# TensorE's and ScalarE's parts of the front's stages, one step later than VectorE's

## The chip, the cores and the metric

The kernel runs on one core of a Trainium2 chip. The metric is the device time of one execution in microseconds (us). A core has five engines with an instruction stream each: TensorE (PE in the profile), VectorE (DVE), ScalarE (ACT), GpSimd (POOL) and SyncE (SP, which only issues DMAs here). Every stream is in order, and the streams meet through semaphores.

## The reference, cut to what matters

```python
h = _L0_tok_ref(x, emb_2, emb_3, emb_4)             # hashed n-gram embeddings, 128 sequences x 128 tokens x 64
h = h + _L0_attn_ref(_layernorm(h), ...)            # attention, one head
h = h + _L0_ffn_ref(_layernorm(h), route_id, ...)   # routed feed-forward, 2 layers, 16 experts
h = h + _L1_attn_ref(_layernorm(h), ...)            # linear attention over channels, norm, gelu MLP
h = h + _L1_ffn_ref(_layernorm(h), ...)             # product keys: 8 heads, top 16 of 64 x 64 pairs,
                                                    # keys and values of these rows, causal attention, Wo
```

In the last block each token and head takes the top 16 of its 64 similarities on either side, the best 16 of their pair sums, and a softmax over these weights rows of a table of 4096 per head.

## The kernel before, in words

Two sequences make a group, so there are 64 groups. The program is a software pipeline over them: `body(i)` has 64 steps `t`, and every engine runs the same list of steps over its own part of the work. In one `body(i)` four groups are in work at different depths:

- **the front** of group i + 2 (embeddings, attention, experts, second attention, MLP, product queries): 27 stages, 0 to 26. Stage k stood in step t = 2k on all engines. Its functions are called `front` on ScalarE, VectorE and TensorE. The similarities (`key_sims`, `sims_copied`) follow in steps 55 to 60.
- **the selection** of group i + 1 on VectorE (`select`, 8 units of 8 steps; units 0, 2, 4, 6 are "dense" heads, units 1, 3, 5, 7 "gathered" heads with three passes over 128x800 each in their slots 5 and 6), and the codes of a dense head (`codes`, slots 6, 7, 8, 9, 11 and 12 of each 16 steps, with a DMA round trip of `z` and of `pieces` through DRAM).
- **the weighted sums**: dense heads on TensorE (`dense_pairs`, `dense_sum`), every step, with VectorE's `bars_for` in every even step for the two tiles that follow, and ScalarE's exp (`dense`, L686) between; gathered heads by 128 row gathers on GpSimd (L494), scaled on ScalarE (L706) and summed on TensorE (L1389, steps 4 and 5 of each 8).
- **the back** of group i (`back`, `scores`): one of 16 attentions per 4 steps, handed in turn from TensorE (scores, L1410 to L1412) to ScalarE (`v_rows`), VectorE (`b_neg`, L1052), ScalarE (`b_probs`, L728), TensorE (L1420), ScalarE, TensorE (L1424) and VectorE (L1067).

The order on an engine is written by hand. Within a step TensorE runs codes (L1332 in slot 6, L1340 in slot 7), back (L1420 or L1424), the pair tiles of the step (L1353, L1355), the dense sum of the tile before (L1366), scores, weighted sum, and the front last. ScalarE runs codes, back, the exp of the tile (L686), copies (L540), select, the scaling (L706), and the front last. VectorE runs the front first, except stages 1, 8, 14, 21 and 25 (`LATE_FRONT`, the second half of a layer norm, which waits for ScalarE's root), then the selection, the back, codes and bars. So L1353 occurs once in each step of TensorE and L686 once in each step of ScalarE, and VectorE's L897 once in each even step: by them a trace can be cut into steps.

The handovers of the front that the prediction speaks of:

- A layer norm: VectorE's `moments` (stages 0, 7, 13, 20, 24), ScalarE's `layer_root` in the same stage, VectorE's `normalize` (xn, L816) one stage on, TensorE's `transpose_norm` (L1190) and ScalarE's copy in the same stage.
- TensorE's scores (L1214, stage 3) to VectorE's row maximum (L837, stage 4); TensorE's last expert matmuls (L1246 and L1247, stage 12) to VectorE's h (L854, stage 13); TensorE's mix (L1263 and L1264, stage 16) to VectorE's maximum (L861, stage 17); TensorE's L1276 (stage 19) to VectorE's x (L872, stage 20).

In slot 6 of each 16 steps TensorE's L1332 overwrites a bank that the weighted sum of the slot before has just filled, so it waits until ScalarE has copied it (kvT, L540):

```python
if stage == 6:
    copied = sums_before(g, d)
    if some(copied):
        pe.wait_ge(kv_copied, copied)
```

And a new back attention starts its scores only when the one two before it has been added up on VectorE:

```python
if some(n - 1):
    pe.wait_ge(y_added, n - 1)
```

Of the kernel before, what the change touches and what calls it, by code (L numbers as in the profile page):

```python
# [111 lines left out]
def tower(nc, x, emb2, emb3, emb4, attn_w, wi_aug, route, wr, br, ws, bs, wo_ffn, bo, qkv_aug, norm_gb,  # L112
          fc1_aug, fc2, bfc2, wq_pk, pk_keys, wq_t, wo, tables_t, const, stage, out):
    ctx = ExitStack()
    with ctx:
# [422 lines left out]
        def _(act):  # L538
# [213 lines left out]
            def body(i):  # L752
                for t in range(STEPS):
                    u, j = t // UNIT_STEPS, t % UNIT_STEPS
                    if valid(i + 1):
                        d, stage = t // 16, t % 16
                        if stage in (6, 7, 9):
                            codes(i + 1, d, stage)
                    if isinstance(i, int) and i == -2:
                        fold_copy(t)  # L760
                    for lag in (4, 0):
                        g, b, stage = back_at(i, t, lag)
                        if valid(g):
                            back(g, b, stage)
                    g, d, k = dense_at(i, t)
                    if valid(g):
                        dense(g, d, k)
                    g, d, k = dense_at(i, t - TILES)
                    if k == 0 and valid(g):
                        dense_copy(g, d)  # L770
                    g, q, r = scale_at(i, t - UNIT_STEPS)
                    if r == 1 and valid(g):
                        sum_copy(g, q)
                    if j == 4 and valid(i + 1):
                        select(i + 1, u)
                    g, q, r = scale_at(i, t)
                    if valid(g):
                        scalings(g, q, r)
                    if valid(i + 2):
                        if t % 2 == 0 and t // 2 <= 26:  # L780
                            front(i + 2, t // 2)
                        if t in SIMS_COPIED_AT:
                            sims_copied(i + 2, SIMS_COPIED_AT.index(t))
# [399 lines left out]
        def _(pe):  # L1183
# [266 lines left out]
            def body(i):  # L1450
                if isinstance(i, int) and i == -1:
                    pe.wait_ge(fold_copied, CHUNKS * CHUNK // BANK_TILES)
                for t in range(STEPS):
                    if valid(i + 1):
                        codes(i + 1, t // 16, t % 16)
                    if isinstance(i, int) and i == -2:
                        fold_tiles(t)
                    for lag in (4, 0):
                        g, b, stage = back_at(i, t, lag)
                        if valid(g):  # L1460
                            back(g, b, stage)
                    g, d, k = dense_at(i, t)
                    if valid(g):
                        dense_pairs(g, d, k)
                    g, d, k = dense_at(i, t - 1)
                    if valid(g):
                        dense_sum(g, d, k)
                    if t % BACK_STEPS == 0 and valid(i):
                        scores(i, t // BACK_STEPS)
                    g, q, r = scale_at(i, t - UNIT_STEPS)  # L1470
                    if r < 2 and valid(g):
                        weighted_sum(g, q, r)
                    if valid(i + 2):
                        if t % 2 == 0 and t // 2 <= 26:
                            front(i + 2, t // 2)
                        if t in SIMS_AT:
                            key_sims(i + 2, SIMS_AT.index(t))

            iterations(pe, body)


# [37 lines left out]
```

## Time and profile before

| | |
|---|---|
| time, median of 2 runs | 12146.55 us (12139.67 to 12153.43) |
| the profiled execution's own time | 12134.57 us |
| its span, first to last instruction | 12132.8 us |
| one body of 64 steps in the steady part (6262.58 to 6449.37) | 186.79 us |
| bodies in which front, selection and back all run (i = 0 to 61) | 62 |
| mean granted TensorE clock | 0.920 |

Times in the rows count from the start of the span. The body that is read closely runs from 6262.58 (its first L1353) to 6449.37. A row of the timeline gives start, duration, engine, line, operation, what is written and read, and in brackets how long the engine was idle just before and what ended that.

### The profile page before, as it was taken

The page shows a single profiled execution, that of the slowest core. Times are in us where ns is not written, and L with a number is a line of the kernel's source. Part 1 is how long each engine was busy: PE and PEld are TensorE (multiplying, and loading weights), DVE is VectorE, ACT ScalarE, POOL GpSimd, SP SyncE. Part 2 cuts the span into 40 slices and gives each one's busy share as a digit, 9 for nine tenths or more (in the row PEclk, how much of TensorE's full clock was granted, in tenths as well). Part 3 has the DMA queues.
Part 4 walks back from the last instruction along what each step waited for, and adds up shares of the span by engine and source line. Part 5 has one row for each costly group of instructions (what it writes and reads, how often), then busy time and mean ns, then how long its engine had stood idle before and what let it go on. Part 6 is the DMA issues. An engine that isn't in the chain of part 4 may idle for free.

```text
span 12132.8 us, 264230 instructions
## 1 busy us (share of the span) xinstructions
PE 9773.6 (81%) x52099; PEld 7113.9 (59%) x52099; DVE 9267.8 (76%) x45115; ACT 7292.5 (60%) x23169; POOL 9035.6 (74%) x8651
## 2 busy tenths in 40 slices
PE   6878788888787888888878888888788888787887
PEld 4555555555565555555655555556555555555555
DVE  5777777777777777777777777777777777777776
ACT  4656566566665666665656565656566665665665
POOL 3777777777777777777777777777777777777776
PEclk8999999999999999999999999999999999999998
DMA  5444444444444444444444444444444444444443
GB/s 162 112 111 109 112 109 114 107 115 108 113 110 113 111 111 110 111 110 111 111 112 110 111 111 111 110 111 110 111 107 112 109 113 108 113 110 112 109 113 93
DMA packets 1333107, 1353.92 MB, mean 112 GB/s; under 512 B 277592, under 2 KB 1157180, under 8 KB 1296636
## 3 DMA queue, kind: packets, MB, share of 16 engines
q1 hardware_dynamic: 1053836, 777.94, 25.6%
q0 software_dynamic: 277744, 558.79, 19.0%
q8 instruction: 571, 9.36, 0.3%
q14 instruction: 956, 7.83, 0.2%
HBM read 1249.56 MB, written 86.13 MB: 110 GB/s over the span
## 4 chain that ended last, share of the span: by engine, by line
DVE 36%; PE 36%; issue 12%; DVEq 8%; ACT 3%; POOL 2%; DMA 2%; ACTq 0%; SPq 0%; POOLq 0%
PE dense_ps L1366 13%; DVE tile_store L1038 5%; DVE onehot L978 4%; DVE onehot L975 4%; PE pair_ps L1353 4%; PE kv_ps L1389 4%; PE pair_ps L1355 3%; DVE tile_store L1033 3%; DVE bars L897 2%; DVEq L974 2%; POOL rows L494 2%; DVE pairs L941 2%; PE turn_ps L1411 2%; DVE pos L924 1%; DVE pos L913 1%
## 5 line engine op out<-in xcount | busy, mean ns | idle before, releaser
L494 POOL DMA_INDIRECT rows<-folded_dram,row_index x8192 | 8576.5, 1047 | 2826.4 <-issue 2722.3
L1366 PE MATMUL dense_ps<-pair_weight,table 128*128 128x256 f32 x16384 | 4627.8, 408 | 2.5 <-ACT pair_weight L686 2.4
L1366 PEld LDWEIGHTS dense_ps<-pair_weight,table 128*128 128x128 f32 x16384 | 3030.2, 206 | 386.8 <-issue 12.0
L686 ACT ACTIVATE pair_weight<-pair_ps 128x512 f32<-128x512 f32 x4096 | 2443.6, 597 | 1180.8 <-PE pair_ps L1355 1133.0
L706 ACT ACTIVATE rows<-rows,weight 128x128 f32<-128x128 f32 x8192 | 2812.1, 395 | 87.3 <-DMA rows<-folded_dram,row_index 78.6
L1353 PE MATMUL pair_ps<-bars,barred 128*128 128x512 bf16 x4096 | 1675.3, 409 | 359.5 <-DVE bars L897 315.8
L1355 PE MATMUL pair_ps<-tile_store,sel 96*128 96x256 bf16 x8192 | 1692.2, 290 | 0.0
L897 DVE TENSOR_TENSOR bars<-rankB,countB 128x1024 bf16<-128x1024 bf16 x2048 | 1403.8, 685 | 46.2 <-PE pair_ps L1355 11.2
L1355 PEld LDWEIGHTS pair_ps<-tile_store,sel 96*128 96x128 bf16 x8192 | 849.5, 104 | 655.3 <-issue 142.6
L1420 PE MATMUL turn_ps<-C,b_probs 128*128 128x128 f32 x1024 | 327.5, 320 | 1047.2 <-ACT b_probs L728 1029.0
L1389 PE MATMUL kv_ps<-C,rows 128*128 128x128 f32 x8192 | 1066.7, 273 | 0.0
L1389 PEld LDWEIGHTS kv_ps<-C,rows 128*128 128x128 f32 x8192 | 922.2, 141 | 52.1
L728 ACT ACTIVATE b_probs<-turn_ps,b_neg 128x128 f32<-128x128 f32 x1024 | 371.8, 363 | 941.8 <-DVE b_neg L1052 941.8
L1420 PEld LDWEIGHTS turn_ps<-C,b_probs 128*128 128x128 f32 x1024 | 155.0, 151 | 1291.8 <-issue 1231.1
L1353 PEld LDWEIGHTS pair_ps<-bars,barred 128*128 128x128 bf16 x4096 | 441.6, 108 | 598.1 <-issue 463.2
L1038 DVE TENSOR_TENSOR tile_store<-tile_store 128x2048 int16<-128x2048 int16 (+3 forms) x1024 | 674.8, 659 | 100.1 <-issue 27.3
L1052 DVE TENSOR_REDUCE b_neg<-turn_ps 128x1 f32<-128x128 f32 x1024 | 290.8, 284 | 514.9 <-ACT v_rows L540 506.5
L1411 PE MATMUL turn_ps<-kvT,x4T_cur 64*128 64x128 f32 x2048 | 560.1, 358 | 0.0
L494 POOL DMA_INDIRECT emb<-in_emb,index_cur x390 | 397.5, 1019 | 206.5 <-issue 118.2
L975 DVE TENSOR_TENSOR onehot<-best_pos,C 128x800 f32<-128x800 uint32 x512 | 508.0, 992 | 44.0
L1067 DVE SCALAR_TENSOR_TENSOR y_sum<-turn_ps,b_rsum,y_sum 128x64 f32<-128x64 f32 x768 | 217.9, 284 | 423.2 <-PE turn_ps L1424 295.4
L978 DVE TENSOR_TENSOR onehot<-onehot,pairs 128x800 f32<-128x800 f32 x512 | 511.1, 998 | 38.1
(203 smaller groups left out, 14591.3 us busy)
## 6 DMA issues: line engine op xcount, KB each, us to landing
tile_store<-z_dram SPq DMA_DIRECT2D x512, 512.0 KB
tile_store<-piece_dram SPq DMA_DIRECT2D x2048, 96.0 KB
rows<-folded_dram,row_index POOLq DMA_INDIRECT x8192
rankB<-code_dram SPq DMA_DIRECT2D x2048, 64.0 KB
countB<-code_dram SPq DMA_DIRECT2D x2048, 32.0 KB
piece_dram<-pieces SPq DMA_DIRECT2D x256, 192.0 KB
rows<-in_tables_t SPq DMA_DIRECT2D x16, 1024.0 KB, 5.9
code_dram<-code SPq DMA_DIRECT2D x256, 64.0 KB, 1.6
```

Of the source, the lines that this page charges most:

```text
L494: return nc.gpsimd.indirect_dma_start(out=dst, out_offset=None, in_=table, in_offset=bass.IndirectOffsetOnAxis(ap=index, axis=0))
L686: nc.scalar.activation(pair_weight[:, k % 2, :], pair_ps[k % 2][:, :], ACT.Exp).then_inc(pair_weight_ready, 1)
L706: last = nc.scalar.activation(rows[:, q % RING, k, :], rows[:, q % RING, k, :], ACT.Copy, scale=weight[:, h, s, k:k + 1])
L897: v.tensor_tensor(bars[:, k // 2 % 2, :, :], rankB[d % 2][:, jb:jb + 4, :], countB[d % 2][:, k // 4:k // 4 + 1, :].broadcast_to([128, 4, C ...
L975: v.tensor_tensor(onehot[:, :, :], best_pos[:, s, :].unsqueeze(2).broadcast_to(shape), iota.unsqueeze(1).broadcast_to(shape), ALU.is_equal)
L978: v.tensor_tensor(onehot[:, :, :], onehot[:, :, :], pairs[:, s, 1, :].unsqueeze(1).broadcast_to(shape), ALU.mult)
L1038: v.tensor_tensor(distance[d % 2][:, 0:width, :], distance[d % 2][:, 0:width, :], distance[d % 2][:, width:2 * width, :], ALU.min)
L1353: mm(ps[:, :], barred[:, :], bars[:, k // 2 % 2, 2 * (k % 2):2 * (k % 2) + 2, :].rearrange("p a t -> p (a t)"), start=True, stop=False)
L1355: last = mm(ps[:, COLS * jh:COLS * (jh + 1)], sel[:, jh, :], tiles[d % 2][:, k, :], start=False, stop=(jh == 1))
L1366: last = mm(dense_ps[:, 0:COLS], table[:, d, 2 * k + jh, :], pair_weight[:, k % 2, COLS * jh:COLS * (jh + 1)], start=(k == 0 and jh == 0), ...
L1389: last = mm(sum_ps, rows[:, q % RING, k, :], ident, start=(k == 0), stop=(k == TOP - 1), is_transpose=True)
L1411: mm(score_ps[p], x4T_cur[:, TOK * s:TOK * (s + 1)], kvT[0:DIM, h, s, :], start=True, stop=False)
```

## The change

In the odd step 2k + 1, and no longer in step 2k, ScalarE and TensorE run their part of front stage k. VectorE keeps its part of stage k in step 2k, and its list is the same word for word. The similarities stay in steps 55 to 60 on both engines.

```diff
@@ the body of ScalarE
                     if valid(i + 2):
-                        if t % 2 == 0 and t // 2 <= 26:
+                        if t % 2 == 1 and t // 2 <= 26:
                             front(i + 2, t // 2)
                         if t in SIMS_COPIED_AT:
                             sims_copied(i + 2, SIMS_COPIED_AT.index(t))
@@ the body of TensorE
                     if valid(i + 2):
-                        if t % 2 == 0 and t // 2 <= 26:
+                        if t % 2 == 1 and t // 2 <= 26:
                             front(i + 2, t // 2)
                         if t in SIMS_AT:
                             key_sims(i + 2, SIMS_AT.index(t))
```

TensorE, inside the loop, steps 20 to 22: L1240 is the front's stage 10, L1389 the weighted sum, L1332 the transpose of the codes that opens step 22.

```order
 L1383 REGISTER_ALU
+L1389 MATMUL kv_ps<-C,rows 128x128 x8
+L1353 MATMUL pair_ps<-bars,barred 128x512
+L1355 MATMUL pair_ps<-tile_store,sel 128x256 x2
+L1363 REGISTER_ALU
+L1366 MATMUL dense_ps<-pair_weight,table 128x256 x2
+L1386 ISA
 L1389 MATMUL kv_ps<-C,rows 128x128 x8
 L1238 ISA
 L1240 MATMUL front_b<-scratch,expert_w 128x256
```

The pairs, the dense sum and the second weighted sum of step 21 now stand ahead of stage 10, which stands between that weighted sum and L1332.

TensorE, inside the loop, steps 24 and 25: L1246 and L1247 are the front's stage 12, L1424 the back's matmul that opens step 26.

```order
 L1412 MATMUL turn_ps<-causal,ident_bf 128x128
+L1353 MATMUL pair_ps<-bars,barred 128x512
+L1355 MATMUL pair_ps<-tile_store,sel 128x256 x2
+L1363 ISA
+L1366 MATMUL dense_ps<-pair_weight,table 128x256 x2
 L1243 REGISTER_ALU
 L1246 MATMUL front_a<-wo_ffn_sb,scratch 128x64
```

Stage 12 now follows the pairs and the dense sum of step 25, which stood behind it.

ScalarE, inside the loop, steps 34 and 35, before the change: L605 is the front's stage 17 (the exp of the mix), L728 the back's exp.

```order
L706 ACTIVATE rows<-rows,weight 128x128 x2
L605 ACTIVATE mix,rowsum<-front_a,rowmax 64x64 x2
L728 ACTIVATE b_probs,b_sum<-turn_ps,b_neg 128x128
L684 REGISTER_ALU
L686 ACTIVATE pair_weight<-pair_ps 128x512
L706 ACTIVATE rows<-rows,weight 128x128 x2
```

The same place with the change:

```order
L706 ACTIVATE rows<-rows,weight 128x128 x2
L728 ACTIVATE b_probs,b_sum<-turn_ps,b_neg 128x128
L684 REGISTER_ALU
L686 ACTIVATE pair_weight<-pair_ps 128x512
L706 ACTIVATE rows<-rows,weight 128x128 x2
L605 ACTIVATE mix,rowsum<-front_a,rowmax 64x64 x2
```

The exp of the mix has gone behind the back's exp, the tile's exp and the scaling of step 35.

## Rows read from the trace of the kernel before

**Rows 1.** The page, busy time of each engine, and the last chain by engine.
```profile
PE 9773.6 (81%) x52099; PEld 7113.9 (59%) x52099; DVE 9267.8 (76%) x45115; ACT 7292.5 (60%) x23169; POOL 9035.6 (74%) x8651
...
DVE 36%; PE 36%; issue 12%; DVEq 8%; ACT 3%; POOL 2%; DMA 2%; ACTq 0%; SPq 0%; POOLq 0%
```

**Rows 2.** Busy time by window, one body: PE, PEld, DVE, ACT, POOL, clock, DMA.
```profile
6262.58:6449.37 186.79, 150.16 (x813) 109.31 (x813) 145.15 (x709) 114.84 (x367) 143.18 (x138) 0.94 0.45 112
```

**Rows 3.** Who waited for whom, whole span: us in total, times, longest.
```profile
PE front_a L1190 <- DVE xn L816: 392.3, 190, 23.5
...
PE kv_ps L1332 <- ACT kvT L540: 240.4, 254, 5.4
...
DVE x L872 <- PE front_a L1276: 91.9, 55, 3.6
```

**Rows 4.** Timeline of TensorE, steps 2 to 7.
```profile
6273.46 0.61 PE L1190 MATMUL front_a<-C,xn 128*64 128x128 f32 x2 [2.15 <-DVE xn L816]
...
6276.54 0.38 PE L1353 MATMUL pair_ps<-bars,barred 128*128 128x512 bf16 x1
...
6284.29 0.38 PE L1332 MATMUL kv_ps<-C,z 128*32 128x128 f32 x2 [0.94 <-ACT kvT L540]
...
6286.07 0.71 PE L1214 MATMUL front_a<-scratch 64*128 64x128 f32 x4
...
6286.99 0.38 PE L1353 MATMUL pair_ps<-bars,barred 128*128 128x512 bf16 x1
```

**Rows 5.** Timeline of VectorE, steps 2 to 9.
```profile
6273.43 0.68 DVE L897 TENSOR_TENSOR bars<-rankB,countB 128x1024 bf16<-128x1024 bf16 x1
...
6275.78 0.28 DVE L1067 SCALAR_TENSOR_TENSOR out_sb<-turn_ps,b_rsum,y_sum 128x64 f32<-128x64 f32 x1 [0.21 <-issue]
...
6286.94 0.42 DVE L837 TENSOR_REDUCE rowmax<-front_a 128x2 f32<-128x256 f32 x1 [1.65 <-PE front_a L1214]
...
6293.16 0.43 DVE L1029 TENSOR_TENSOR pieces<-resid,pieces 128x256 bf16<-128x256 f32 x1 [0.92 <-ACT pieces L540]
```

**Rows 6.** Timeline of TensorE and VectorE, steps 21 to 26.
```profile
6326.75 0.60 PE L1240 MATMUL front_b<-scratch,expert_w 128*128 128x256 f32 x2
...
6330.47 0.38 PE L1332 MATMUL kv_ps<-C,z 128*32 128x128 f32 x2 [0.94 <-ACT kvT L540]
...
6338.46 0.39 PE L1353 MATMUL pair_ps<-bars,barred 128*128 128x512 bf16 x1
...
6338.68 0.29 DVE L854 TENSOR_TENSOR h<-h,front_a 128x128 f32<-128x128 f32 x1
...
6339.94 0.38 PE L1353 MATMUL pair_ps<-bars,barred 128*128 128x512 bf16 x1
```

**Rows 7.** Timeline of VectorE and TensorE, steps 33 to 40.
```profile
6363.69 0.26 DVE L861 TENSOR_REDUCE rowmax<-front_a 64x2 f32<-64x128 f32 x1
...
6375.32 0.28 DVE L1067 SCALAR_TENSOR_TENSOR y_sum<-turn_ps,b_rsum,y_sum 128x64 f32<-128x64 f32 x1 [2.12 <-PE turn_ps L1424]
...
6376.40 0.66 PE L1276 MATMUL front_a<-mixT,scratch 64*128 64x64 f32 x4
...
6377.20 0.29 DVE L872 TENSOR_TENSOR x<-x,front_a 128x128 f32<-128x128 f32 x1 [1.59 <-PE front_a L1276]
```

**Rows 8.** Timeline of TensorE and VectorE, steps 50 to 57.
```profile
6411.20 0.38 PE L1190 MATMUL front_a<-C,xn 128*64 128x128 f32 x2 [2.20 <-DVE xn L816]
...
6413.48 0.28 DVE L1067 SCALAR_TENSOR_TENSOR y_sum<-turn_ps,b_rsum,y_sum 128x64 f32<-128x64 f32 x1 [0.21 <-issue]
...
6414.17 0.27 PE L1410 MATMUL turn_ps<-C,kvT 128*128 128x128 f32 x1
...
6428.81 0.43 DVE L1029 TENSOR_TENSOR pieces<-resid,pieces 128x256 bf16<-128x256 f32 x1 [1.76 <-ACT pieces L540]
```

**Rows 9.** One gather of GpSimd; and the window behind the wait of rows 4.
```profile
6404.77 0.94 POOL L494 DMA_INDIRECT rows<-folded_dram,row_index  x1 [0.30 <-issue]
...
6273.10:6276.40 3.30, 2.94 (x9) 2.09 (x10) 2.76 (x16) 1.90 (x6) 2.42 (x3) 0.50 0.21 55
```

## The prediction

> **What bounds the kernel now.** I read the page first. No engine is full: TensorE is busy 81% of the span and VectorE 76%, and the last chain gives 36% to each of the two [rows 1]. That is the sign of two engines that take turns. The busy times of one body say the same: 150.16 us of TensorE and 145.15 us of VectorE in 186.79 us [rows 2]. The turns show when the timeline is cut into steps. Every 16 steps hold one dense and one gathered head. In slots 9 to 15 VectorE has the heavy passes and falls behind, and TensorE waits for it. In slots 1 to 8 VectorE has little, catches up, and waits for results of TensorE and ScalarE. So a body is four quarters, and each hands over twice: VectorE to TensorE early, TensorE (often through ScalarE) to VectorE around slots 6 to 10. What counts for the time is how far the second handover moves, because VectorE is busy without a wait worth naming from there to the next quarter.
>
> The list of waits shows what the change aims at: TensorE's L1190 waits 392.3 us in 190 cases for xn, three in most bodies [rows 3]. One step later xn is there. It also shows what the change may hurt: VectorE waits for TensorE's results of the front, 91.9 us in 55 cases for L1276 alone [rows 3], and these results come one step later.
>
> **The change, handover by handover.** Nothing is added or removed. VectorE's list, GpSimd's gathers and SyncE's queue stay as they are, and no DMA is issued by a moved part. Where an engine is never short of work, the order inside a pair of steps does not move its place at the next even step. So a moved piece counts in three ways only: a wait that it no longer has, a wait that it fills, and a result that comes later. VectorE to ScalarE and TensorE gains a step of slack, ScalarE and TensorE to VectorE loses one. A step of TensorE with nothing but tiles is 6339.94 - 6338.46 = 1.48 us long [rows 6].
>
> *Quarter 1 (steps 0 to 15).* L1190 waits 2.15 us for xn, and step 4 starts at 6276.54 [rows 4]. Without that wait the next bound is VectorE's bars, done at 6273.43 + 0.68 = 6274.11 [rows 5]; the back's exp on ScalarE comes slightly after, so I put step 4 at 6274.3, 2.2 us earlier. The scores of step 4 then meet the sum out_sb, done at 6275.78 + 0.28 = 6276.06 [rows 5], some 0.6 us after TensorE would be ready: 1.6 us remain. In step 6 L1332 waits 0.94 us for ScalarE's kvT [rows 4]. Now stage 2 stands in that gap and is longer than it, so the wait is gone: 2.5 us. L1214 moves behind L1340 and a step of tiles. Until now L1340 stood behind L1214 and L1353 started at 6286.99, 0.92 us after L1214's start of 6286.07 [rows 4], of which 0.64 is L1214 itself; so L1214 goes back by 0.28 + 1.48 = 1.76 us and, with 2.5 gained, starts at about 6285.3, 0.75 us earlier. VectorE's rowmax, which waited for it to the end [rows 5], gains these 0.75 us. The 0.92 us that VectorE then waited for ScalarE's pieces [rows 5] go too, since stage 4's exp no longer stands ahead of that copy on ScalarE. Together -1.6 us. Bounds: -2.5 (if rowmax were not held) and 0 (if the scores or a clock step eat the gain).
>
> *Quarter 2 (16 to 31).* Here L1190 did not wait, and TensorE starts from the back's exp as before. L1240 lasts 0.60 us, some 0.43 of it before the next instruction starts (an estimate from these rows), and L1332 waits 0.94 [rows 6]. The copy that L1332 waits for comes no sooner against the weighted sum, so the short L1240, moved into the gap, saves its own 0.43 us and not 0.94. I add 0.2 us (an estimate) for L1420, whose exp is no longer behind a relu on ScalarE. But L1246 and L1247 now come behind the tiles of step 25. VectorE's h began at 6338.68, right as they ended [rows 6]: it now begins 1.48 - 0.65 = 0.8 us later. VectorE is on the path from there. **+0.8 us.** Bounds: 0 and +1.5.
>
> *Quarter 3 (32 to 47).* The mix L1264 ends a step later, so VectorE's maximum at 6363.69 starts up to 1.48 us later (I take 1.2), and mixn after it. That is covered: VectorE later waits 2.12 us for L1424 [rows 7]. If this cover were gone it would cost up to 1.2. L1332's wait shrinks by the short L1270, put at 0.3, and 0.2 more is won at L1420 as in quarter 2: 0.5 together. L1276 goes behind L1340 and the tiles of step 39, 1.76 us as above, and x had waited 1.59 us for it already [rows 7]: 1.76 - 0.5, **+1.2 us.** Bounds: 0 and +3.0. In step 42 L1190's wait for xn goes, but step 44 meets VectorE's bars and the back's exp at once, so nothing is gained there. The same holds for stage 22: ScalarE's copy for L1424 gets ahead of the gelu and its table loads, and then TensorE meets the bars.
>
> *Quarter 4 (48 to 63).* L1190 waits 2.20 us and the scores start at 6414.17 [rows 8]. Without the wait they start when y_sum is done, 6413.48 + 0.28 = 6413.76 plus some 0.15 for the handover: 0.3 us gained of 2.20. L1332's wait (240.4 us over 254, 0.95 each [rows 3]) is filled by the long stage 26: 1.3 us. On ScalarE the two copies of stage 26 now stand ahead of the codes, which takes back 0.4, an estimate from two copies of 0.5 us or so less the gap that they fill. VectorE waits 1.76 us for pieces [rows 8], so the rest reaches it: **-0.95 us.** Bounds: -1.35 and 0.
>
> The sum is -1.6 + 0.8 + 1.2 - 0.95 = -0.55 us in a body, 34 us in 62 bodies. Made against the profiled execution this is 12134.6 - 34 = 12100.6. That execution was 12.0 us under the median of the runs, so the forecast of the median is 12112 us.
>
> Behind the wait of quarter 1 TensorE's granted clock was 0.50, its lower level of 1.2 GHz, for the 3.30 us of the window, in which it was busy 2.94 us [rows 9]. My sum gives nothing for it, since step 4 would meet the bars and then y. The Trainium skill (TensorE: Matmul & The Clock Gate, HAM oscillation — how this bites in real kernels) prices such a stretch at half its length. By that rule an estimate is 1.7 us for each that disappears, and some 100 us less over 62 bodies if each saved one on the path. The trace agrees on the slow stretch, but places it ahead of VectorE's bound.
>
> **The rivals.**
> *A, the results don't hold VectorE up* (late h and x are covered, gains stay): -1.6 - 0.95 is -2.55 us a body, 12146.6 - 158 = 11988. For it: L1190's waits are the larger number. Against it: x waited already, and h had no slack at all [rows 6, 7].
> *B, every wait for xn turns into time:* 392.3 us less would be 11754. GpSimd stands against it. Each gather has 0.30 us of issue before it [rows 9], so in the body 143.18 + 138 x 0.30 = 184.6 of 186.79 us are taken [rows 2], and 2.2 us are spare, 136 us over 62 bodies. Over the span it is 9035.6 + 8651 x 0.30 = 11631 us [rows 1]. So B ends at 12010 by the one and not under 11631 by the other; I put it at 11850, near the price of the waits.
> *C, slower: TensorE's results reach VectorE one step late where it already stands waiting.* Place: rowmax in step 8, h in 26, x in 40. Price without gains upstream: 1.76 - 0.92 (the pieces wait absorbs that much) + 1.48 + 1.76 = 4.1 us a body, 253 us, 12400. It decides where TensorE isn't earlier by the 2.5, 0.65 and 0.5 us that I gave it. In part (half of it, 12270) it needs only one of the gains to fail.
> *D, the turns reset each quarter and nothing moves:* 12146. For it: both ends of each quarter are set by VectorE's unchanged list.
>
> **How the numbers follow.** My sum and its neighbourhood (12060 to 12170, which holds D): 0.60, 0.12 of it D. A: 0.15. B: 0.03. C: 0.22, of which 0.04 for its full price. The range 12000 to 12240 takes in A's upper part and C's lower half, that is -2.35 and +1.5 us a body, and leaves some 2 in 10 outside. A measurement tells about 2% (243 us, 3.9 us a body) from no change. Only B is that much faster, 0.03, and only C in full that much slower, 0.04.
>
> **What would show it right or wrong.** Right: L1190's waits for xn nearly gone from the list of waits; L1332's gone in steps 6 and 54 and halved in 22 and 38; VectorE's wait for L1276 larger, and new waits of h for L1247 and of the mix's maximum for L1264; rowmax still waiting for L1214. Quarters 1 and 4 shorter by 1.6 and 1, quarters 2 and 3 longer by about 1 each. Wrong: a body shorter by more than 2 us (A, and then VectorE's waits for L1247 and L1276 are short), or longer by more than 1.5 us (C, where VectorE's waits have grown in all three places and TensorE stands no earlier at L1332).

## The result, and the profile after

The changed kernel takes 11986.3 us (median of 2 runs, 11980.15 to 11992.44) where the kernel before takes 12146.55: ratio 0.988 with the interval 0.985 to 0.990. That is 160 us less, 2.6 us in a body, where 34 us were forecast. It is 14 us below the low end of the range. The profiled execution took 11992.44 us.

The page first: busy time of each engine, and by engine the chain that ended last. They answer to [rows 1].

```profile
PE 9719.6 (81%) x52099; PEld 7097.4 (59%) x52099; DVE 9222.6 (77%) x45115; ACT 7235.8 (60%) x23169; POOL 9152.4 (76%) x8651
...
DVE 28%; POOL 26%; PE 19%; issue 16%; DVEq 7%; DMA 2%; ACT 1%; SPq 0%; POOLq 0%; ACTq 0%
```

GpSimd (POOL) had 2% of the chain and has 26%, and TensorE fell from 36% to 19%. GpSimd's busy time went up by 117 us, though it runs the same gathers. The waits say the same (who waited for whom, us in total, times, longest), and they answer to [rows 3]:

```profile
POOL rows L494 <- issue: 2469.8, 8103, 0.3
...
ACT rows L706 <- DMA rows<-folded_dram,row_index: 813.7, 259, 8.6
...
DVE rowmax L837 <- PE front_a L1214: 208.2, 64, 8.6
...
DVE x L872 <- PE front_a L1276: 201.8, 64, 4.8
PE kv_ps L1332 <- ACT kvT L540: 185.4, 184, 5.0
...
PE front_a L1190 <- DVE xn L816: 167.6, 133, 24.3
...
DVE h L854 <- PE front_a L1247: 105.3, 64, 14.4
...
DVE rowmax L861 <- PE front_a L1264: 96.1, 59, 9.4
```

Five rows of the same view of the kernel before that did not stand ahead of the prediction:

```profile
POOL rows L494 <- issue: 2722.3, 8129, 5.1
...
DVE rowmax L837 <- PE front_a L1214: 112.3, 63, 7.8
...
ACT rows L706 <- DMA rows<-folded_dram,row_index: 78.6, 17, 8.2
...
DVE h L854 <- PE front_a L1247: 15.6, 2, 15.3
DVE rowmax L861 <- PE front_a L1264: 15.3, 17, 7.8
```

Read together: VectorE now waits for TensorE's late results in every body, 611.4 us at the four places (208.2 + 201.8 + 105.3 + 96.1) where it was 235.1. L1190's waits fell by 225 us; of the 167.6 that are left, 70.0 are stage 21's, in step 43. L1332's, cut into steps, are gone in step 6 (58.5 us to 0.4), fell in steps 22 and 38 (59.9 to 36.2, 55.4 to 49.2) and grew in step 54 (66.7 to 99.5). And ScalarE stands 813.7 us before L706 for gathered rows, ten times as long as before. The longest gap of issue before a gather was 5.1 us and is now 0.3: GpSimd takes its gathers one right behind the other.

The handovers of one body of the changed kernel (first L1353 at 6200.94), to be held against [rows 4, 5, 7]:

```profile
6212.49 0.38 PE L1190 MATMUL front_a<-C,xn 128*64 128x128 f32 x2
...
6212.95 0.38 PE L1353 MATMUL pair_ps<-bars,barred 128*128 128x512 bf16 x1
...
6220.23 0.38 PE L1332 MATMUL kv_ps<-C,z 128*32 128x128 f32 x2
...
6223.53 0.71 PE L1214 MATMUL front_a<-scratch 64*128 64x128 f32 x4
...
6224.40 0.42 DVE L837 TENSOR_REDUCE rowmax<-front_a 128x2 f32<-128x256 f32 x1 [3.17 <-PE front_a L1214]
...
6313.56 0.29 DVE L872 TENSOR_TENSOR x<-x,front_a 128x128 f32<-128x128 f32 x1 [3.11 <-PE front_a L1276]
```

In quarter 1 of this body L1190 and L1332 have no wait any more. Counted from the body's first L1353, step 4 starts at 12.01 us (13.96 before), L1332 at 19.29 (21.71), L1214 at 22.59 (23.49) and rowmax at 23.46 (24.36). So early in quarter 1 the chain of the prediction is there link by link: 1.95, 2.42, 0.90 and 0.90 us, where it had 2.2, 2.5, 0.75 and 0.75. VectorE's x waits 3.11 us for L1276, where it waited 1.59 [rows 7].

Over 57 bodies (i = 3 to 59), busy time by window, first of before, then of after (columns as in [rows 2]):

```profile
860.03:11499.91 10639.88, 8628.76 (x45943) 6264.33 (x45943) 8238.90 (x40130) 6462.07 (x20578) 8045.55 (x7692) 0.92 0.45 111
```

```profile
855.13:11355.94 10500.81, 8574.77 (x45944) 6248.20 (x45943) 8197.27 (x40129) 6411.25 (x20578) 8155.08 (x7697) 0.93 0.46 112
```

A body is 10639.88 / 57 = 186.66 us before and 184.22 after. With 0.305 us of issue before each of GpSimd's instructions (2469.8 / 8103, above), GpSimd has 8045.55 + 7692 x 0.305 = 10392 of 10640 us taken before, and 8155.08 + 7697 x 0.305 = 10503 of 10501 after. GpSimd is full. Before, nearly all its spare time, 4.15 us a body of 4.4, lay in one place, in step 30 (worked out from all records of L494).

The next table cuts these bodies at ScalarE's L686 of steps 0, 16, 32 and 48. It is worked out from all records of L686 and of the granted clock, for each kernel with its own 57 bodies; each figure is the mean in us. The experiments below refer to it.

| kernel | Q1 | Q2 | Q3 | Q4 | body | at the lower clock |
|---|---|---|---|---|---|---|
| before | 51.52 | 45.12 | 45.30 | 44.72 | 186.66 | 28.5 |
| after | 49.21 | 44.28 | 45.41 | 45.33 | 184.22 | 25.9 |
| e4 before, 14 gathers | 51.31 | 45.29 | 44.72 | 44.79 | 186.11 | 27.7 |
| e3 after, 14 gathers | 48.95 | 44.36 | 45.34 | 43.15 | 181.81 | 23.9 |
| e1 stages 1, 8, 14, 21, 25 | 49.69 | 43.72 | 44.86 | 44.80 | 183.07 | 21.5 |
| e2 stages 2, 10, 18, 26 | 50.11 | 44.96 | 45.42 | 43.53 | 184.02 | 30.2 |
| e7 both sets | 48.47 | 43.39 | 43.92 | 47.35 | 183.13 | 25.9 |
| e14 both sets, 14 gathers | 48.42 | 43.30 | 44.32 | 43.56 | 179.60 | 22.4 |
| e10 after, results back | 48.16 | 43.03 | 44.23 | 47.70 | 183.12 | 29.2 |
| e9 stage 1 | 49.76 | 45.49 | 44.80 | 44.63 | 184.68 | 23.3 |
| e8 stage 8 | 51.61 | 43.89 | 46.34 | 44.71 | 186.54 | 29.1 |
| e13 stage 8 as plain matmuls | 51.46 | 45.60 | 44.73 | 44.77 | 186.55 | 28.0 |
| e16 stage 16 | 51.37 | 44.81 | 44.35 | 44.68 | 185.21 | 25.6 |
| e15 stages 8, 16 | 51.30 | 43.62 | 44.36 | 45.07 | 184.34 | 25.2 |
| e6 ScalarE only | 50.92 | 45.00 | 44.85 | 44.21 | 184.98 | 34.1 |
| e5 TensorE only | 53.89 | 49.45 | 50.57 | 48.63 | 202.55 | 41.4 |
| e11 before, waits filled | 51.39 | 44.73 | 42.87 | 46.88 | 185.87 | 16.9 |

### The profile page after: what moved, and what is told of

It is laid out like the page before. It is cut to its first block, busy times and chain, and to the rows that moved or that the text cites. A ratio compares the mean times of both kernels' runs of the same rounds, so it can differ in the third digit from the quotient of the medians.

```text
span 11990.6 us, 264230 instructions
## 1 busy us (share of the span) xinstructions
PE 9719.6 (81%) x52099; PEld 7097.4 (59%) x52099; DVE 9222.6 (77%) x45115; ACT 7235.8 (60%) x23169; POOL 9152.4 (76%) x8651
## 4 chain that ended last, share of the span: by engine, by line
DVE 28%; POOL 26%; PE 19%; issue 16%; DVEq 7%; DMA 2%; ACT 1%; SPq 0%; POOLq 0%; ACTq 0%
POOL rows L494 24%; PE dense_ps L1366 7%; DVE tile_store L1038 4%; DVE onehot L978 3%; DVE onehot L975 3%; POOL emb L494 2%; DVE tile_store L1033 2%; PE kv_ps L1389 2%; PE pair_ps L1353 2%; PE pair_ps L1355 2%; DVE bars L897 2%; DVE pairs L941 2%; DVEq L974 1%; DVE pos L924 1%; DMA rows<-folded_dram,row_index 1%
## 5 line engine op out<-in xcount | busy, mean ns | idle before, releaser
L494 POOL DMA_INDIRECT rows<-folded_dram,row_index x8192 | 8596.8, 1049 | 2569.2 <-issue 2469.8
L1366 PEld LDWEIGHTS dense_ps<-pair_weight,table 128*128 128x128 f32 x16384 | 3022.5, 206 | 542.2 <-issue 167.6
L706 ACT ACTIVATE rows<-rows,weight 128x128 f32<-128x128 f32 x8192 | 2818.3, 397 | 819.6 <-DMA rows<-folded_dram,row_index 813.7
L686 ACT ACTIVATE pair_weight<-pair_ps 128x512 f32<-128x512 f32 x4096 | 2436.4, 595 | 1213.3 <-PE pair_ps L1355 1173.9
L1353 PE MATMUL pair_ps<-bars,barred 128*128 128x512 bf16 x4096 | 1668.1, 407 | 466.5 <-DVE bars L897 460.5
L897 DVE TENSOR_TENSOR bars<-rankB,countB 128x1024 bf16<-128x1024 bf16 x2048 | 1404.6, 686 | 29.2 <-PE pair_ps L1355 9.6
L728 ACT ACTIVATE b_probs<-turn_ps,b_neg 128x128 f32<-128x128 f32 x1024 | 375.4, 367 | 1437.5 <-DVE b_neg L1052 1436.5
L1389 PE MATMUL kv_ps<-C,rows 128*128 128x128 f32 x8192 | 1066.4, 273 | 0.0
L1420 PE MATMUL turn_ps<-C,b_probs 128*128 128x128 f32 x1024 | 325.0, 317 | 839.0 <-ACT b_probs L728 831.0
L1389 PEld LDWEIGHTS kv_ps<-C,rows 128*128 128x128 f32 x8192 | 921.2, 141 | 52.1
L1353 PEld LDWEIGHTS pair_ps<-bars,barred 128*128 128x128 bf16 x4096 | 435.4, 106 | 637.2 <-issue 517.5
L1420 PEld LDWEIGHTS turn_ps<-C,b_probs 128*128 128x128 f32 x1024 | 150.3, 147 | 1019.7 <-issue 971.3
L1038 DVE TENSOR_TENSOR tile_store<-tile_store 128x2048 int16<-128x2048 int16 (+3 forms) x1024 | 674.9, 659 | 100.2 <-issue 27.3
L494 POOL DMA_INDIRECT emb<-in_emb,index_cur x390 | 485.0, 1243 | 209.0 <-issue 118.2
L1424 PE MATMUL turn_ps<-v_rows,b_probsT 128*128 128x64 f32 x2048 | 377.9, 266 | 231.4 <-ACT b_probsT L540 227.1
L981 DVE TENSOR_REDUCE row_index<-onehot 128x16 int32<-128x800 f32 x512 | 504.8, 986 | 41.1
```

The costliest lines, as they stand in the source:

```text
L494: return nc.gpsimd.indirect_dma_start(out=dst, out_offset=None, in_=table, in_offset=bass.IndirectOffsetOnAxis(ap=index, axis=0))
L686: nc.scalar.activation(pair_weight[:, k % 2, :], pair_ps[k % 2][:, :], ACT.Exp).then_inc(pair_weight_ready, 1)
L706: last = nc.scalar.activation(rows[:, q % RING, k, :], rows[:, q % RING, k, :], ACT.Copy, scale=weight[:, h, s, k:k + 1])
L897: v.tensor_tensor(bars[:, k // 2 % 2, :, :], rankB[d % 2][:, jb:jb + 4, :], countB[d % 2][:, k // 4:k // 4 + 1, :].broadcast_to([128, 4, C ...
L1038: v.tensor_tensor(distance[d % 2][:, 0:width, :], distance[d % 2][:, 0:width, :], distance[d % 2][:, width:2 * width, :], ALU.min)
L1353: mm(ps[:, :], barred[:, :], bars[:, k // 2 % 2, 2 * (k % 2):2 * (k % 2) + 2, :].rearrange("p a t -> p (a t)"), start=True, stop=False)
```

## The experiments

Ratios are to the kernel before, with their 95% intervals. The lines of most of these kernels lie one or two further down than in the rows of before.

### GpSimd with room: e4 and e3

Both kernels issue 14 of the 16 row gathers of each weighted sum, and wait for 14. The last two rows of each gathered sum are so not loaded anew; the scaling and the summing still run over 16.

```diff
+GATHERS = 14
-                for k in range(TOP):
+                for k in range(GATHERS):
                     gather(rows[:, q % RING, k, :], folded_dram, row_index[:, q // PAIR, q % PAIR, k:k + 1]).then_inc(rows_loaded[q % RING], 16)
...
-                    act.wait_ge(rows_loaded[q % RING], 16 * TOP * (g * (SUMS // RING) + q // RING + 1))
+                    act.wait_ge(rows_loaded[q % RING], 16 * GATHERS * (g * (SUMS // RING) + q // RING + 1))
```

e4 is the kernel before with this edit:

> The kernel before with 14 instead of 16 row gathers per weighted sum (the last two rows of each sum are stale). Theory G says that GpSimd had room before: 12146 within 20 us, and ScalarE's 78.6 us of waits for rows go. Rival (the gathers hold both kernels, by their traffic or otherwise): as much faster as the changed kernel gets with 14 gathers.

e3 is the changed kernel with it:

> The changed kernel with 14 instead of 16 row gathers per weighted sum (the last two rows of each sum are stale; everything else is computed as before), which takes 128 x 2 / 16 = 16 gathers of 1.25 us, 20 us, off GpSimd in a body. Theory G (GpSimd's gathers hold the changed kernel in the last quarter, where ScalarE waits 813.7 us for rows against 78.6 before): the quarter falls back by what it lost, 1 to 2.5 us a body, so 11840 to 11925 us. Rival (GpSimd is beside the path, the last quarter is late for the order on ScalarE alone): 11986 within 20 us, though ScalarE's waits for rows vanish.

Measured: e4 12061.8 us, 0.9951 [0.9934, 0.9968]; e3 11795.4 us, 0.973 [0.9714, 0.9746]. Both gained more than I expected: e4 is 67 us faster where I had put it within 20, so the gathers cost the kernel before a little too (0.55 us a body, in quarter 3), and e3 is below its range. GpSimd's full stretch is gone in e3; it now waits for VectorE's indices (from the list of waits of e3):

```profile
POOL rows L495 <- DVE row_index L982: 1442.0, 187, 70.6
```

So with room on GpSimd the change is worth 12061.8 - 11795.4 = 266 us, 4.3 us a body, and with 16 gathers 160. The difference is in quarter 4: 45.33 with 16 gathers and 43.15 with 14. GpSimd takes back 2.2 us there, and at most 0.3 in the others; in the kernel before, the same edit does nothing to quarter 4.

### Which stages bring it: e1, e2, e7, e14

e1 moves only the stages with a second half of a layer norm, those whose L1190 waits for xn. e2 moves only the stages that land in front of L1332's wait. e7 moves both sets. e14 is e7 with the 14 gathers of e3, and leaves out the same rows. The edit is the same in ScalarE's and in TensorE's body; that of e1:

```diff
+ACT_MOVED = (1, 8, 14, 21, 25)
+PE_MOVED = (1, 8, 14, 21, 25)
-                        if t % 2 == 0 and t // 2 <= 26:
+                        if t // 2 <= 26 and (t % 2 == 1) == (t // 2 in ACT_MOVED):
                             front(i + 2, t // 2)
```

> Only the five stages with the layer norm's transpose (1, 8, 14, 21, 25) run one step later on TensorE and ScalarE; all others as before. No result goes late to VectorE. My account of the change says: quarter 1 gains up to 1.6 us through the wait for xn, quarter 4 0.3, and the other quarters nothing: 12146 - 62 x 1.5, about 12050 (12020 to 12100). Rival (the gain of the change is made in the gap before L1332 and by ScalarE's order): 12130 to 12160.

> Only stages 2, 10, 18 and 26, which then stand in the gap before L1332, run one step later on TensorE and ScalarE. By the terms of my sum the gap is worth 0.94 + 0.43 + 0.3 + 1.06 less 0.4 us, 2.3 us a body, if nothing takes it back: 12146 - 145 = 12000 (11980 to 12060). Rival (the wait for xn makes the gain and this gap is beside the path): 12120 to 12160.

> The stages of the two former edits together (1, 2, 8, 10, 14, 18, 21, 25, 26) run one step later on TensorE and ScalarE; the rest stays in the even steps, among it every stage whose result goes straight to VectorE (3, 12, 16, 19). If the gains of the two edits add up (3.6 and 2.6 us a body), the body is 180.5 us and the time about 11760. If GpSimd's gathers hold the body at about 182 us, 11850 to 11880. If they overlap in one handover, no better than the better of the two, 11930.

> Stages 1, 2, 8, 10, 14, 18, 21, 25 and 26 one step later, with 14 instead of 16 row gathers per weighted sum (the last two rows of each sum are stale). If GpSimd alone held that order at 183.1 us a body, the gains of the two edits add up: 180 to 181 us a body, 11680 to 11770. If it is at 183 here too, something else holds it, 11900.

Measured: e1 11931.5 us, 0.9848 [0.9831, 0.9866]. e2 11982.7, 0.9888 [0.987, 0.9906]. e7 11924.1, 0.9835 [0.9817, 0.9852]. e14 11654.2, 0.9608 [0.9592, 0.9624]. Five stages of 27 bring more than the whole change (a body of 183.07 us against 184.22), and nine bring no more than the five (183.13). My terms made e1 too small: it is below its range of 12020 to 12100. e2 is in its range. e7 came out at the number that I had given to gains that overlap in one handover, but that isn't the reason. One row by window over the 57 bodies of e1 shows why its gain and e2's don't add up in e7:

```profile
848.64:11283.55 10434.91, 8423.16 (x45145) 6150.27 (x45943) 8227.14 (x40130) 6438.63 (x20577) 8088.80 (x7698) 0.94 0.47 113
```

8088.80 + 7698 x 0.305 = 10437 of 10435 us: GpSimd is full in e1 already, though the chain of its page names GpSimd for only 6% (33% in e7). With room they do add: e1 alone gains 3.59 us a body and e2 2.64, 6.23 together, and e14 gains 6.51 against e4 (186.11 - 179.60).

### Single stages: e9, e8, e16, e15

The same edit with only stage 1, only stage 8, only stage 16, and with 8 and 16.

> Only stage 1 runs one step later, so that TensorE doesn't wait for xn in step 2. By my account quarter 1 gets shorter by up to 1.6 us: 12129 - 100, 12030. If the clock's effect in quarter 2 hangs on quarter 1 (rival of the run before), quarter 2 gets shorter by 1.2 us too, and the time is about 11950.

> Only stage 8 (the transposes that TensorE ran in step 16, without having waited for xn) runs one step later. By my account on record it is worth nothing, 12129 within 12. Theory K (in quarter 2 the gain is TensorE's clock, which comes back sooner behind the long wait of step 16 when the transposes don't stand there): half-clock time in steps 16 and 17 falls by 2 to 3 us a body and the time by 1.2 us a body, to about 12050. Rival (the shorter half-clock time in quarter 2 comes from the shift of everything by quarter 1): no change in either.

> Stage 16 alone one step later. Theory R: the stretch of lower clock at step 32 (6.3 us in a mean body of the kernel before) is 2 us shorter, quarter 3 gains some 0.8 us less what the later mix costs VectorE (0 to 0.8): body 185.9 to 186.7, ratio 0.996 to 1.000. Rival T (the later mix reaches the end of the quarter, the clock does nothing): quarter 3 longer by 0.5 to 1.2 us, stretch as before, ratio 1.002 to 1.007.

> Stages 8 and 16 alone one step later on TensorE and ScalarE. With stage 8 alone the stretch of lower clock at step 16 became 2.3 us shorter and quarter 2 1.2 us, and quarter 3 gave 1.0 back, in a longer stretch at step 32. Theory R (a front stage that stands right behind the long wait of L1420 in steps 16 and 32 prolongs the stretch there, and taken away it does not): quarter 2 1.2 us shorter as with stage 8 alone, quarter 3 no longer given back, body 185.1 to 185.7, ratio 0.990 to 0.995. Rival S (what quarter 2 gains comes back as a longer stretch at step 32 whatever stands there): quarter 3 at 46.2 or more, body 186.4 or more, ratio 0.998 to 1.003.

Measured: e9 12007.5 us, 0.9896 [0.9878, 0.9913]. e8 12125.3, 0.999 [0.9981, 1.0]. e16 12057.6, 0.9933 [0.991, 0.9956]. e15 12000.4, 0.9886 [0.9862, 0.9909].

e9 is the wait of L1190 in step 2: quarter 1 is 1.76 us shorter, near the 1.6 that remained of this wait in my sum. Quarter 2 is 0.37 longer.

e8 and e16 move stages that had no wait for a late operand in front of them. Each shortens its quarter: stage 8 quarter 2 by 1.23 us, stage 16 quarter 3 by 0.95, though stage 16 makes the mix late. What happens can be seen where TensorE resumes after its long wait at L1420 in step 16. First the kernel before, a body whose quarters are near the mean, TensorE's timeline from the resumption, and windows of 2 us from there:

```profile
10617.14 0.45 PE L1420 MATMUL turn_ps<-C,b_probs 128*128 128x128 f32 x1 [6.05 <-ACT b_probs L728]
...
10621.02 0.29 PE L1412 MATMUL turn_ps<-causal,ident_bf 128*128 128x128 bf16 x1
10621.38 0.61 PE L1190 MATMUL front_a<-C,xn 128*64 128x128 f32 x2
10621.78 0.63 PE L1353 MATMUL pair_ps<-bars,barred 128*128 128x512 bf16 x1
```

```profile
10619.14:10621.14 2.00, 2.00 (x7) 1.13 (x5) 1.76 (x14) 0.61 (x3) 1.45 (x2) 0.50 0.94 151
10621.14:10623.14 2.00, 1.93 (x8) 1.26 (x8) 1.84 (x12) 0.82 (x4) 1.39 (x3) 0.50 1.00 128
10623.14:10625.14 2.00, 2.00 (x8) 1.49 (x7) 1.89 (x13) 1.00 (x3) 1.70 (x2) 0.53 0.21 66
10625.14:10627.14 2.00, 2.00 (x13) 1.60 (x12) 1.23 (x9) 1.45 (x4) 1.39 (x3) 1.00 0.12 33
```

Then the same place of e15:

```profile
9752.22 0.45 PE L1422 MATMUL turn_ps<-C,b_probs 128*128 128x128 f32 x1 [6.05 <-ACT b_probs L730]
...
9756.09 0.29 PE L1414 MATMUL turn_ps<-causal,ident_bf 128*128 128x128 bf16 x1
9756.18 0.62 PE L1355 MATMUL pair_ps<-bars,barred 128*128 128x512 bf16 x1
```

```profile
9754.22:9756.22 2.00, 2.00 (x8) 1.14 (x7) 1.76 (x14) 0.77 (x4) 1.45 (x2) 0.50 0.87 126
9756.22:9758.22 2.00, 2.00 (x13) 1.52 (x13) 1.83 (x12) 1.30 (x4) 1.39 (x3) 0.89 0.70 104
9758.22:9760.22 2.00, 2.00 (x13) 1.49 (x11) 1.88 (x13) 1.65 (x6) 1.70 (x2) 1.00 0.25 66
```

The wait is the same, 6.05 us, and TensorE does the same up to L1412. Both run at half clock. The clock is back 7.9 us after the resumption in the kernel before, and 4.4 us after it in e15, where stage 8's L1190 no longer stands behind L1412. Over the 57 bodies the lower clock lasts on average 7.43 us behind this resumption in before, 5.12 in e8 and 4.72 in e15. In before it is over 7 us in 41 bodies, in e8 and e15 over 6 in none. In step 32 it is 6.34 us on average in before and over 7 in 28 bodies, and in e16 3.92 and over 6 in none.

That the stretch itself takes the time, and not only the 0.6 us of L1190 that left the place, can be read from the kernel before alone, where every body has the same lists. In its 41 bodies with a long stretch at step 16 (8.59 us in the mean) quarter 2 takes 45.72 us, in the 16 others (4.46 us) 43.59: 2.13 us for 4.13 us of half clock. At step 32 the 28 long ones (9.35) have a quarter 3 of 46.43 us and the 29 others (3.43) one of 44.21: 2.22 us for 5.92. Part of it comes back later: over quarters 2 and 3 together the bodies with a long stretch at step 16 are 1.0 us longer, not 2.1. The short bodies of before are as fast as e8 in quarter 2 (43.89 with 5.12 us) and as e16 in quarter 3 (44.35 with 3.92).

e8 alone gives the gain back: its stretch at step 32 grows to 8.55 us and quarter 3 by 1.04. With stage 16 out of step 32 as well (e15) it doesn't: quarter 3 is 0.94 shorter than before, and the body 2.3 us. So theory R holds in this, that what stands behind the wait sets how long the stretch is, and S and T fall. Both sizes are above those of R: I had 185.1 to 185.7 for e15's body, and it is 184.34; the gain of stage 16 has no visible charge for the late mix.

### What kind of matmul stands there: e13

Stage 8 stays in step 16, but its two transposes are done as plain matmuls with the identity.

```diff
-                    last = nc.tensor.transpose(front_a[0:DIM, TOK * s:TOK * (s + 1)], src[:, s, :], ident)
+                    if n == 1:
+                        last = mm(front_a[0:DIM, TOK * s:TOK * (s + 1)], src[:, s, :], ident, start=True, stop=True)
+                    else:
+                        last = nc.tensor.transpose(front_a[0:DIM, TOK * s:TOK * (s + 1)], src[:, s, :], ident)
```

> The kernel before with the two transposes of stage 8 (L1190 in step 16) issued as plain matmuls against the identity, at the same place. Theory T (the clock stays low longer behind the wait because transposes stand in the stretch): the low clock behind L1420 of step 16 lasts 5 us instead of 7.4, as with stage 8 moved, and quarter 2 is about 1.2 us shorter. Rival (it is the place of the tiles, not the kind of instruction): 7 to 8 us and quarter 2 unchanged.

Measured: 12132.7 us, 1.0002 [0.9992, 1.0011], and a stretch of 7.79 us where it was 7.43. In the time of a body, that it is a transpose plays no part; the place does. The quarters did shift: quarter 2 is 0.48 us longer than before, and quarter 3 is 0.57 shorter, with a stretch at step 32 of 4.70 us where it was 6.34.

### What the late results cost: e10

The changed kernel with stages 3, 12, 16 and 19, whose results VectorE takes, back in the even steps:

```diff
+ACT_MOVED = tuple(k for k in range(27) if k not in (3, 12, 16, 19))
+PE_MOVED = tuple(k for k in range(27) if k not in (3, 12, 16, 19))
```

> The changed kernel with stages 3, 12, 16 and 19 back in the even steps on both engines, so that the results for VectorE's row maximum, h, the mix's maximum and x come as early as before. By the prices on record the late results cost 1.48 and 1.76 us in quarters 2 and 3 and some 0.9 in quarter 1; the quarters get shorter by 0.9, 0.7 and 0.4 to 1.2 us if that is right. GpSimd may hold the sum at about 182 us a body: 11850 to 11900. Rival (late results are covered): 11970 to 12000, as the changed kernel.

Measured: 11923.6 us, 0.9832 [0.9815, 0.985]. Against after, quarter 1 is 1.05 us shorter (rowmax on time), quarter 2 1.25 (h), quarter 3 1.18 (x and the mix). Quarter 4 is 2.37 longer, because GpSimd, full here too, makes up the difference. So the late results hold VectorE up by 3.5 us a body before GpSimd's floor hides most of it. That is rival C's mechanism, 85% of its full 4.1 us. It is a net figure: e10 also puts stage 16 back behind the wait of step 32, which by e16 costs 0.95 us, so without that the late results would come to some 4.4 us, an estimate that no run tried. The time is 24 us above my 11850 to 11900.

### Whose order it is: e6 and e5

e6 moves only ScalarE's stages, e5 only TensorE's (ACT_MOVED is all 27 and PE_MOVED is empty, and the other way round).

> Only ScalarE's part of every stage runs one step later; TensorE's stays in the even steps. TensorE keeps its waits for xn and for kvT, and no matmul moves. By my account ScalarE's order alone is worth 0.9 us in quarter 1 (pieces no longer behind an exp), 0.2 in quarters 2 and 3, and costs where TensorE or VectorE now waits for a copy one step later (xnT before L1206, the mix): 12129 within 40. Rival (the gain sits in ScalarE's order): under 12050.

> Only TensorE's part of the front's stages moved, ScalarE's stays in the even steps. ScalarE's copies then stand ahead of its work of the odd step and wait there for TensorE. Theory U (the order of ScalarE is a gain by itself, 0.7% as measured, and the rest of the change, 0.5%, is TensorE's): ratio 0.990 to 0.998, since ScalarE's new waits only lie in front of exps that TensorE feeds a step later anyway. Rival V (ScalarE's exps and the back's exp are held up behind these copies, a step in each of 27 stages): slower, ratio 1.005 to 1.03, with the waits of L1353, L1366 and L1420 for ScalarE grown.

Measured: e6 12044.9 us, 0.9933 [0.9917, 0.995]. e5 13116.7 us, 1.0807 [1.0778, 1.0836]. e6 is under 12050, where only its rival had put it. ScalarE's order alone brings 1.7 us a body, though TensorE is at half clock for 34.1 us of it instead of 28.5. What the back has on ScalarE no longer stands behind a copy that waits for TensorE. In before the copy behind L1190 waited 564.6 us (253 times) and VectorE's b_neg for v_rows 506.5 us (243). From the waits of e6:

```profile
DVE b_neg L1054 <- ACT v_rows L542: 86.6, 69, 10.9
...
ACT xnT L542 <- PE front_a L1192: 11.0, 2, 7.1
```
Moving TensorE alone is the reverse and far worse, 15.9 us a body; theory V is right and its range too small. From the waits of e5:

```profile
PE turn_ps L1422 <- ACT b_probs L730: 1323.1, 695, 6.0
ACT pair_weight L688 <- PE pair_ps L1357: 1315.4, 1401, 3.3
DVE b_neg L1054 <- ACT v_rows L542: 908.3, 264, 10.9
...
ACT xnT L542 <- PE front_a L1192: 700.4, 246, 7.1
```

ScalarE stands for a TensorE piece that is a step away, and the back's exp and v_rows queue behind it.

### The clock by itself: e11

The kernel before, with 36, 18, 8 and 26 bf16 matmuls of 256 columns, whose result nobody reads, ahead of L1420's wait in steps 16, 32, 48 and 64:

```diff
                 if stage == 4:
+                    if b % 4 == 3:
+                        for _ in range(FILLERS[b // 4]):
+                            mm(pair_ps[0][:, 0:256], barred[0:TILE_ROWS, :], sel[:, :, :].rearrange("p a c -> p (a c)"), start=True, stop=True)
                     pe.wait_ge(b_probs_ready, n + 1)
```

> The kernel before with 36, 18, 8 and 26 extra bf16 matmuls of 256 columns (into the bank that the next tile overwrites) ahead of the four waits of L1420 at steps 16, 32, 48 and 64, so that TensorE isn't idle there. Theory K (half-clock time behind the long waits is on the path, and is worth up to half its length): half-clock time falls from 28.5 us a body by 10 us or more, and the time falls by some 2 to 4 us a body, down to where GpSimd is full at 183: 11910 to 12020. Rival (what TensorE does behind these waits has cover): 12120 to 12150, or slower by what the extra matmuls reach over the wait.

Measured: 12094.1 us, 0.9966 [0.9955, 0.9978]. The lower clock fell from 28.5 to 16.9 us a body and the body by 0.8, which is in neither range that I had named. Two windows of one body show the split, quarter 3 and quarter 4 of e11:

```profile
4300.92:4343.95 43.03, 36.97 (x218) 26.73 (x217) 35.25 (x173) 29.50 (x91) 33.28 (x32) 1.00 0.47 117
4343.95:4390.87 46.92, 40.40 (x229) 31.11 (x228) 35.61 (x174) 28.42 (x90) 36.25 (x35) 0.94 0.45 113
```

Quarter 3 runs at full clock throughout, where it had 6.0 us of half clock, and is 2.4 us shorter in the mean. Quarter 4 is 2.2 us longer. The trace shows where: TensorE needs 15.98 us from step 50 to step 54 (mean over the 57 bodies, first L1353 to first L1353) where it needed 13.85. It waits for xn in step 50 as before. But the clock, which had been low ahead of this wait (3.1 us in steps 48 and 49, now none), is low behind it, 5.0 us instead of 0.5. The first row is of before, the second of e11 (one line further down), and the window begins in that wait:

```profile
1380.24 0.39 PE L1190 MATMUL front_a<-C,xn 128*64 128x128 f32 x2 [2.03 <-DVE xn L816]
```

```profile
4351.65 0.61 PE L1191 MATMUL front_a<-C,xn 128*64 128x128 f32 x2 [2.19 <-DVE xn L817]
```

```profile
4351.00:4353.00 2.00, 1.35 (x6) 0.95 (x7) 1.83 (x9) 0.62 (x3) 1.39 (x3) 0.55 0.12 33
```

Quarter 2 has 3.5 us less of half clock and is only 0.4 shorter. In e11 stage 8's L1191 starts on average 4.24 us after the resumption in step 16, exactly as in before, because VectorE's xn isn't there sooner: there TensorE now waits 1.4 us in the mean, and the faster clock ahead of it buys nothing. Behind it the clock does count. In 28 bodies there is no half clock, and quarter 2 takes 43.85 us; in the 29 others there are 6.7 us of it, and it takes 45.57.

## Why the prediction was wrong

**The bound.** Engines that take turns in quarters: right, up to the point where the gain reached GpSimd. I had put 2.2 spare us a body on GpSimd, from the body that I read closely, and used that only as the end of rival B, at 12010. It caps every case, mine too. In the mean of 57 bodies there were 4.4 (10640 - 10392 over 57); 1.9 of them went into GpSimd's own instructions, which became longer, and the rest is the 2.4 us that the body shrank by.

**Quarter 1** (-1.6 forecast): -2.31. The chain of L1190, y, L1332 and rowmax is right, and each link within 0.3 us. The runs tell most of the rest apart: the wait for xn gave 1.76 us (e9) where I had 1.6, the gap before L1332 gave 1.41 (e2) where I had 0.94, and the late rowmax takes 1.05 back (e10), which makes -2.12 if they add up.

**Quarter 2** (+0.8 forecast): -0.84. This is the step that failed. The cost was right in kind and nearly in size: a late h costs 1.25 us (e10), where I had 1.48 before the gains upstream. But I had written that where an engine is never short of work the order inside a pair does not move its place at the next even step, and so gave nothing for taking stage 8 out of step 16. It does move it: 1.23 us in e8 and 1.50 in e15, through a stretch at half clock that is 2.3 and 2.7 us shorter. The late h and the freed place about balance. The short L1240 in its gap gave 0.16 (e2) where I had 0.43, and the 0.4 to 0.7 us that are left of the gain aren't told apart by a run.

**Quarter 3** (+1.2 forecast): +0.11. The same step. x waits 1.5 us longer, where I had 1.76 - 0.5. Stage 16 out of step 32 gives 0.95 back (e16), for which I had nothing. With that already taken off, the late results still cost 1.18 (e10).

**Quarter 4** (-0.95 forecast): +0.61, and -1.64 with room on GpSimd (e3 against e4). The gain upstream is larger than mine, and GpSimd takes more than all of it.

**The clock.** I set it down in a sentence beside the sum and gave it nothing, because step 4 would meet VectorE's bars. For step 2 that stands. For steps 16 and 32 I never looked, since L1190 didn't wait there. The Trainium skill (TensorE: Matmul & The Clock Gate, HAM oscillation — how this bites in real kernels) prices a half-clock stretch at half its length. In e15 2.7 us less of it took 1.50 us off quarter 2, in e16 2.4 us less took 0.95 off quarter 3, and the long and short bodies of before differ by 2.13 us for 4.13: the runs agree roughly. In e11 11.6 us less took 0.8 off the body: there they don't, since TensorE then met xn in step 16, and the clock fell behind the wait of step 50 instead.

**The rivals.** A's number, 11988, is the measured one by luck, since its mechanism is wrong: the results do hold VectorE up (611.4 us of waits, and e10). C's mechanism is there at 3.5 us, and didn't decide, since the clock and ScalarE's order outweighed it. ScalarE's share I had at 0.92 us in quarter 1 (the copy of the pieces) and 0.2 twice, less 0.4 in quarter 4, 0.9 in all; e6 says 1.7, and quarter 4 got 0.51 shorter by it and not longer. B's cap of GpSimd is what the kernel runs into.

**The signs named ahead.** The longer waits of x, h and the mix came. L1190's waits fell by 57% and not to nearly none; those of step 43 mostly stayed (97.5 us to 70.0). L1332's fell by 23% in all (240.4 to 185.4). They went in step 6, as forecast. In step 54 they grew by half, and in steps 22 and 38 they fell by 40% and 11% where I had half. Quarter 2 became shorter and quarter 4 longer, both against the sign. The body was shorter by more than 2 us, which I had named as the sign of A, but the waits for L1247 and L1276 aren't short, as A wanted.

## What to carry to other kernels

Before a gain is summed up, add the issue gaps to the busy time of every engine over many bodies, not one: the engine with the least room caps all the gains together, and here it was one that no wait had named. Move only the stages that wait for an operand or fill a gap, and leave those whose result the next engine takes at once: nine stages of 27 gave 0.984 (and five 0.985) where all gave 0.988, and both neighbours of a handover must move together (e5). When TensorE comes out of a long wait, look at what stands right behind it, because an instruction there can cost more than its duration: L1190 lasts 0.6 us there, and the quarter gained 1.2.

## What the hardware showed that I had not expected

- GpSimd's 390 gathers of embeddings became longer by being issued at other times: 1019 ns on average before and 1243 after, 87 us in all. Before, 61 of them took over 1.2 us, and 190 do now; 204 lie over VectorE's writes of tile_store (L1038 and its neighbours), where 5 lay before, and 123 of those 204 are among the long ones. That these writes lengthen them wasn't tried by itself. The two rows of the pages, first before, then after:

```profile
L494 POOL DMA_INDIRECT emb<-in_emb,index_cur x390 | 397.5, 1019 | 206.5 <-issue 118.2
```

```profile
L494 POOL DMA_INDIRECT emb<-in_emb,index_cur x390 | 485.0, 1243 | 209.0 <-issue 118.2
```

- After the same wait of 6.05 us and the same instructions, TensorE's lower clock lasted either 3.9 to 5.9 us or 7.6 to 9.3, and with stage 8 (L1190, 0.6 us) taken from that place the long case was gone. Why is open. Plain matmuls in the place of the transposes didn't make it shorter (7.79 us in the mean against 7.43, e13).
